# DLRM tower on one Trainium2 core: product factors read from PSUM, one field moved from one-hot to gather, and the z and top layers run over pairs of tiles

## The diff under test

- Five fields, not six, are picked by one-hot; field 25 is now gathered, so a tile needs 21 indirect DMAs.
- VectorE copies each tile of `emb` into two PSUM banks (`near`), and every product of fields reads one factor from there and the other from `emb` in SBUF.
- z and the top layers run once per unit, the units being tiles 0, 1-2, 3-4, 5-6 and 7, with 256 columns for a pair. T, TP and `across` exist once, twice as wide.
- z1 comes behind z2, both in one PSUM bank, and ScalarE takes z when both are done.
- ScalarE fills `mov` with all 26 fields at once, after the last transpose of the tile. Within a pair the fills for the second tile stand inside `take_t`, from evacuation 8 of the first tile on.

```diff
-PICKED = (4, 6, 13, 14, 24, 25)
-PICK0 = HALF
+PICKED = (4, 6, 13, 14, 24)
+PICK0 = HALF + 1
 PICK1 = PICK0 + len(PICKED)
...
-V_AFTER = ((0, 1), (2, 3), (4, 5), (6, 7), (8,), ())
+V_AFTER = ((0, 1), (2, 3), (4, 5), (6, 7), (8,))
 
 TOP3_AT = 3
-Z1_AT = 12
 TILES = B // P
+UNITS = ((0,), (1, 2), (3, 4), (5, 6), (7,))
+PB = 2 * P
...
-        tmem = [sb(f"T{n}", [P, TPAIR * P]) for n in range(2)]
-        T = [m[:].rearrange("r (c b) -> r c b", b=P) for m in tmem]
-        TP = [sb(f"TP{n}", [P, len(PAIRED), P]) for n in range(2)]
-        hot = tmem[0][:, 0:RING * B // 2].bitcast(BF16).rearrange("p (s b) -> p s b", b=B)
-        table = tmem[1][0:PICK_ROWS, 0:n_pick * SLICES * K].rearrange("p (s k) -> p s k", k=K)
-        parts = tmem[1][0:PICK_ROWS, n_pick * SLICES * K:n_pick * SLICES * K * 5 // 2].bitcast(BF16).rearrange(
+        tmem = sb("T", [P, TPAIR * PB])
+        T = tmem[:].rearrange("r (c b) -> r c b", b=PB)
+        TP = sb("TP", [P, len(PAIRED), PB])
...
-        zps = [bank(f"zps{n}") for n in range(2)]
-        mps = [bank(f"mps{n}") for n in range(2)]
-        pick_bank = [(zps + mps)[i % 4] for i in range(n_pick)]
+        z_bank, m_bank = bank("z_bank"), bank("m_bank")
+        near = [bank(f"near{n}") for n in range(2)]
+        zps = [z_bank[:, s * PB:(s + 1) * PB] for s in range(2)]
+        mps = [m_bank[:, 0:PB], z_bank[:, 0:PB]]
+        yps = m_bank[0:1, 0:PB]
+        pick_bank = [([z_bank, m_bank] + near)[i % 4] for i in range(n_pick)]
...
+            def bring_near(n, s):
+
+                dve.wait_ge(turned[0], n + 1)
+                if s:
+                    dve.wait_ge(turned[1], n + 1)
+                    dve.wait_ge(turned[2], n + 1)
+                if n == 0:
+                    dve.wait_ge(pick_ready, n_pick if s else 3)
+                nc.vector.tensor_copy(
+                    near[s][:, 0:2 * U_HALF * HALF].rearrange("p (u f) -> p u f", f=HALF),
+                    emb[:, n * 2 * U_HALF:(n + 1) * 2 * U_HALF, s * HALF:(s + 1) * HALF]).then_inc(near_ready[s], 1)
+
...
-                dve.wait_ge(turned[(0, 0, 1, 2)[g]], n + 1)
-                if g == 1 and n == 0:
-                    dve.wait_ge(pick_ready, n_pick)
+                s = min(g, 1)
+                dve.wait_ge(near_ready[s], n + 1)
                 u = (2 * n + h) * U_HALF
                 e = emb[:, u:u + U_HALF, :]
+                x = near[s][:, h * U_HALF * HALF:(h + 1) * U_HALF * HALF].rearrange("p (u f) -> p u f", f=HALF)
+                o = s * HALF
...
-                        e[:, :, p0:p0 + np_].unsqueeze(3).to_broadcast(shape),
+                        x[:, :, p0 - o:p0 - o + np_].unsqueeze(3).to_broadcast(shape),
...
-                            q[:, :, row:row + w], e[:, :, p0 + p:p0 + p + 1].to_broadcast([P, U_HALF, w]),
+                            q[:, :, row:row + w], x[:, :, p0 + p - o:p0 + p + 1 - o].to_broadcast([P, U_HALF, w]),
...
-                for g in range(len(TURNS)):
-                    turn(n, g)
-                    if g == 0:
-                        products(n, 0, 0)
-                        products(n, 1, 0)
-                    else:
-                        products(n, g + 1, 0)
+                turn(n, 0)
+                bring_near(n, 0)
+                products(n, 0, 0)
+                turn(n, 1)
+                turn(n, 2)
+                bring_near(n, 1)
+                for g in range(1, 4):
+                    products(n, g, 0)
...
-            def fill_mov(n, h, first):
-
-                if first:
-
+            def fill_mov(n, h, g):
+
+                if g == 0:
                     act.wait_ge(turned[0], n + 1)
-
+                    act.wait_ge(turned[-1], n + 1)
                     act.wait_ge(half_used[h], n + 1)
-                else:
-
-                    act.wait_ge(turned[-1], n + 1)
-                f0, f1 = (0, HALF) if first else (HALF, F)
                 u = (2 * n + h) * U_HALF
-                for g in range(FOUR):
-                    last = nc.scalar.copy(mov[h][g * K:(g + 1) * K, :, g, 1 + f0:1 + f1],
-                                          emb[g * K:(g + 1) * K, u:u + U_HALF, f0:f1])
-                if not first:
+                last = nc.scalar.copy(mov[h][g * K:(g + 1) * K, :, g, 1:1 + F], emb[g * K:(g + 1) * K, u:u + U_HALF, :])
+                if g == FOUR - 1:
                     last.then_inc(mov_ready[h], 1)
 
-            def take_t(n, before=None):
-
-                par = n % 2
+            def take_t(n, before=None, fill_last=False, fill_next=False):
+
+                at = [n in unit and unit.index(n) for unit in UNITS if n in unit][0] * P
...
+                    if fill_last and k % 2 == 0 and k < 2 * FOUR:
+                        fill_mov(n, 1, k // 2)
+                    if fill_next and k % 2 == 0 and k >= 2 * FOUR:
+                        fill_mov(n + 1, 0, k // 2 - FOUR)
+
+            def take_z(i, w):
 
                 for s in range(2):
-                    act.wait_ge(z_full, 2 * n + (s + 1))
-                    nc.scalar.activation(z[:, s, :], zps[s][:, 0:P], ACT.Identity,
+                    act.wait_ge(z_full, 2 * i + 2)
+                    nc.scalar.activation(z[:, s, 0:w], zps[s][:, 0:w], ACT.Identity,
                                          bias=cin_bk[:, s:s + 1]).then_inc(z_ready, 1)
 
-            def take_h1(n):
-                if n == 0:
...
-            for n in range(TILES - 1):
-                take_t(n, n - 1 if n else None)
-                for h in range(2):
-                    fill_mov(n + 1, h, True)
-                take_z(n)
-                take_h1(n)
-                fill_mov(n + 1, 0, False)
-                take_h2(n)
-                fill_mov(n + 1, 1, False)
-            take_t(TILES - 1, TILES - 2)
-            take_z(TILES - 1)
-            take_h1(TILES - 1)
-            take_h2(TILES - 1)
-            take_y(TILES - 1)
-            act.wait_ge(h_ready, 7 * TILES)
+                for g in range(FOUR):
+                    fill_mov(0, h, g)
+
+            for i, unit in enumerate(UNITS):
+                w, after = len(unit) * P, unit[-1] + 1
+                for n in unit:
+                    take_t(n, i - 1 if i and n == unit[0] else None, fill_last=n != unit[0], fill_next=n != unit[-1])
+                if after < TILES:
+                    for g in range(FOUR):
+                        fill_mov(after, 0, g)
+                take_z(i, w)
+                take_h1(i, w)
+                if after < TILES:
+                    for g in range(FOUR):
+                        fill_mov(after, 1, g)
+                take_h2(i, w)
+            take_y(len(UNITS) - 1)
...
-            def make_z(n):
-                par = n % 2
+            def make_z(i, w):
+                n = UNITS[i][-1]
+                if i:
+                    pe.wait_ge(h_ready, 7 * i - 1)
                 for c in range(2):
 
                     for bk in (c, c + 2):
                         pe.wait_ge(tps_free[bk], 4 * n + 5)
                     pe.wait_ge(v_ready, c + 1)
                     for n2, (j, col) in enumerate(Z2[c]):
-                        if c == 1 and n2 == Z1_AT:
-                            make_z1(n)
                         v = (V0[c] + j) * H
-                        moving = T[par][0:RN[c], col, :] if col < TPAIR else TP[par][0:RN[c], col - TPAIR, :]
-                        last = nc.tensor.matmul(zps[1][:, 0:P], V[0:RN[c], v:v + H], moving,
+                        moving = T[0:RN[c], col, 0:w] if col < TPAIR else TP[0:RN[c], col - TPAIR, 0:w]
+                        last = nc.tensor.matmul(zps[1][:, 0:w], V[0:RN[c], v:v + H], moving,
                                                 start=(c == 0 and n2 == 0), stop=(c == 1 and n2 == len(Z2[1]) - 1))
                 last.then_inc(z_full, 1)
-
-            def make_z1(n):
-
-                par = n % 2
-                if n:
-
-                    pe.wait_ge(h_ready, 7 * n)
-                nc.tensor.matmul(zps[0][:, 0:P], small["z1a"][0:RN[0], 0:H], T[par][0:RN[0], TONE[0], :],
+                make_z1(i, w)
+
+            def make_z1(i, w):
+
+                nc.tensor.matmul(zps[0][:, 0:w], small["z1a"][0:RN[0], 0:H], T[0:RN[0], TONE[0], 0:w],
                                  start=True, stop=False)
-                pe.wait_ge(across_ready[par], (n // 2 + 1) * (16 * len(XQ)))
+                pe.wait_ge(across_ready, (i + 1) * (16 * len(XQ)))
                 m = XQ[0][1] * HALF
-                nc.tensor.matmul(zps[0][:, 0:P], small["xa"][0:m, 0:H], across[par][0:m, :], start=False, stop=False)
-                nc.tensor.matmul(zps[0][:, 0:P], small["z1a"][0:RN[1], H:], T[par][0:RN[1], TONE[1], :],
+                nc.tensor.matmul(zps[0][:, 0:w], small["xa"][0:m, 0:H], across[0:m, 0:w], start=False, stop=False)
+                nc.tensor.matmul(zps[0][:, 0:w], small["z1a"][0:RN[1], H:], T[0:RN[1], TONE[1], 0:w],
                                  start=False, stop=True).then_inc(z_full, 1)
...
```

(133 more changed lines are left out.)

10 lines of the change are left out of this document (4 added, 6 removed).

## The computation

```python
def _cin_layer(x_prev, x0, W, b):
    return jnp.einsum('bik,bjk,hij->bhk', x_prev, x0, W) + b[None, :, None]
x1 = _cin_layer(e, e, W1, b1)        # e: 1024 x 26 x 32
x2 = _cin_layer(x1, e, W2, b2)
z = jnp.sum(jnp.concatenate([x1, x2], axis=1), axis=-1)   # 1024 x 256
h = jnp.concatenate([z, dense_ctx], axis=1)
h = jnp.maximum(h @ W_top1 + b_top1, 0.0)                 # 512
h = jnp.maximum(h @ W_top2 + b_top2, 0.0)                 # 256
y = h @ W_top3                                            # 1
```

## Where the time went without the edit

| | |
|---|---|
| median of 3 runs | 295.68 us (293.19 to 296.27) |
| the profiled execution: its time, its span | 295.52 us, 293.7 us |
| PE (matmul) busy | 265.4 us, 90% of the span |
| POOL (GpSimd) busy | 192.6 us, 66% |
| ACT (ScalarE) busy | 161.8 us, 55% |
| DVE (VectorE) busy | 157.6 us, 54% |
| mean granted TensorE clock | 0.971 of full speed |

### Its profile

One profiled execution on the slowest core, in us unless ns is written; L12 is line 12 of the kernel. 1 busy time (PEld: TensorE's weight loads), 2 busy tenths in 40 slices (PEclk: granted clock), 3 DMA queues, 4 the chain that ended last, 5 costly groups with the idle time before them and its releaser, 6 DMA issues.

```text
span 293.7 us, 6564 instructions
## 1 busy us (share of the span) xinstructions
PE 265.4 (90%) x2546; PEld 241.3 (82%) x2546; DVE 157.6 (54%) x603; ACT 161.8 (55%) x497; POOL 192.6 (66%) x168
## 2 busy tenths in 40 slices
PE   0993999749846999999999999999999999989997
PEld 0441576649856999999999999999999999989996
DVE  7009976995999966904570547064707641671000
ACT  3452434195602876486738666764867386647613
POOL 5778712787888777877787778787877777700000
PEclk9998999968959999999999999999999999999999
DMA  7997763994010000100100020002001100200010
GB/s 250 242 298 191 176 183 69 327 421 153 9 30 9 15 11 16 33 17 14 25 21 15 12 37 10 16 15 35 13 13 25 26 15 13 37 3 2 0 26 1
DMA packets 20304, 20.73 MB, mean 71 GB/s; under 512 B 3768, under 2 KB 18724, under 8 KB 19505
## 3 DMA queue, kind: packets, MB, share of 16 engines
q1 hardware_dynamic: 14407, 11.48, 14.0%
q0 software_dynamic: 5696, 7.22, 9.4%
q10 hardware_dynamic: 170, 1.61, 1.9%
HBM read 15.08 MB, written 5.22 MB: 69 GB/s over the span
## 4 chain that ended last, share of the span: by engine, by line
PE 71%; DMA 11%; ACT 7%; DVE 7%; SPq 2%; issue 2%; DVEq 0%; ACTq 0%
PE tps L763 35%; PE zps L782 16%; DMA w<-in_top1d 5%; PE tps L711 5%; PE tps L814 3%; DVE V L533 3%; ACT mov L581 3%; PE zps L725 3%; PE tps L735 3%; ACT late L625 3%; DMA udram<-scratch 2%; PE mps L725 2%; DMA w<-in_w 2%; PE zps L832 1%; SPq L321 1%
## 5 line engine op out<-in xcount | busy, mean ns | idle before, releaser
L352 POOL DMA_INDIRECT rows<-in_tbl,idx x160 | 187.8, 1174 | 51.1 <-issue 48.5
L763 PE MATMUL tps<-mov,prod 128*127 128x112 f32 (+1 forms) x1024 | 119.3, 278 | 4.9 <-ACT mov L581 4.1
L763 PEld LDWEIGHTS tps<-mov,prod 128*127 128x127 f32 (+1 forms) x1024 | 116.7, 194 | 8.1 <-issue 5.9
L601 ACT COPY T<-tps 127x272 f32<-127x272 f32 (+1 forms) x128 | 46.2, 366 | 37.4 <-PE tps L763 31.8
L782 PE MATMUL zps<-T,V 127*128 127x128 f32 (+1 forms) x464 | 56.9, 282 | 7.2 <-DVE V L535 4.5
L782 PEld LDWEIGHTS zps<-T,V 127*128 127x128 f32 (+1 forms) x464 | 55.2, 198 | 7.5 <-issue 7.5
L446 DVE STREAM_TRANSPOSE emb<-rows 128x416 f32<-128x416 f32 (+2 forms) x24 | 13.7, 584 | 81.5 <-DMA rows<-in_tbl,idx 81.5
L581 ACT COPY mov<-emb 32x208 f32<-32x208 f32 x128 | 47.6, 372 | 14.7 <-DVE emb L446 13.2
L474 DVE TENSOR_TENSOR prod<-emb 128x32 f32<-128x32 f32 (+4 forms) x320 | 43.0, 205 | 0.0
L466 DVE TENSOR_TENSOR prod<-emb 128x640 f32<-128x640 f32 (+4 forms) x80 | 38.6, 519 | 0.0
L711 PE MATMUL tps<-w,w1f 128*128 128x512 f32 (+3 forms) x48 | 20.4, 587 | 11.7 <-DMA w<-in_w 6.9
(11 more groups left out here) (52 smaller groups left out, 150.0 us busy)
## 6 DMA issues: line engine op xcount, KB each, us to landing
udram<-scratch SPq DMA_DIRECT2D x22, 169.0 KB
rows<-in_tbl,idx POOLq DMA_INDIRECT x160, 2.4
w<-in_w SPq DMA_DIRECT2D x2, 832.0 KB, 6.0
late<-pids_dram ACTq DMA_DIRECT2D x1, 1536.0 KB, 11.0
late<-in_top SPq DMA_DIRECT2D x1, 1028.0 KB, 10.1
small<-in_small SPq DMA_DIRECT2D x1, 793.5 KB, 14.0
T<-in_tbl SPq DMA_DIRECT2D x6, 125.0 KB
cross<-T SPq DMA_DIRECT2D x8, 84.5 KB
```

The source lines that it names most:

```text
L352: nc.gpsimd.indirect_dma_start(out=rows[par][:, f * K:(f + 1) * K], out_offset=None, in_=tables[f], in_offset=bass.IndirectOffsetOnAxis(ap ...
L601: last = nc.scalar.copy(dst[:, :, :, u0:u0 + EVAC], src)
L763: last = nc.tensor.matmul(tps[bk][0:RN[c], v * w:(v + 1) * w], prod[h][:, u, R0[c]:R0[c] + RN[c]], mov[h][:, u, :, :], start=True, stop=True)
```

## Expected

TensorE alone would end about 4 us earlier, but GpSimd's gathers bring tile 6 at about 221.5 us; 5.4, 14.6, 15.3, 8, 29.6 and 0.5 behind it sum to 295, device time 297 us, range 291 to 308.

## Measured

Run time went up by 0.82%.

The changed kernel takes 297.53 us (median of 7 runs, 296.43 to 299.6), the kernel before 295.6 us beside it (7 runs, 293.19 to 297.28). The ratio is 1.0082, 95% interval 1.0048 to 1.0115: slower by 0.8%. The profiled execution of the changed kernel has a span of 296.9 us against 293.7; it took 298.99 us, 1.5 us above the median, where that of the kernel before (295.52) lies at its median. An execution more than 1.5% above the fastest of its kernel is left out of the ratios.

A forecast was written before the change was run, and what follows sets the result against it.

The forecast's parts named there:

- three outcomes: Kernel time against before: faster by over 1% 0.27, within 1% 0.35, slower by over 1% 0.38.
- what held tile 6: Gathers on GpSimd set when tile 6 is transposed, about 221.5 us; the new order wants it near 216.
- 10 us of disturbance: Gathers up to tile 6: V sums and the dense split on VectorE still disturb them, about 10 us.
- The steps behind tile 6: After tile 6's transpose: evacuations and fills 5.4, products 14.6, z 15.3, top layers 8, tile 7 29.6 plus 0.5 us.
- TensorE's saving by pairs: z and top layers: a 256-column pass takes 0.218 us, so one pair saves under 1 us.
- pairs ask for gathers before they are there: Within a pair, ScalarE stops mid-evacuation until the second tile is transposed, so gathers are wanted earlier.
- The pick that goes: At the start, one one-hot pick fewer takes away 2.7 us of TensorE.
- The PSUM factor frees GpSimd: Gathers beside products: one factor from PSUM removes most of the hold (2.55 us a gather, 1.25 undisturbed).
- the opposite case: PSUM reads don't free GpSimd: gathers near 1.4 us, tile 6 at about 236, end near 311 us.
- the rival: Strongest, slower rival: PSUM reads don't free GpSimd; tile 6 at about 236, kernel ends near 311 us.

## Review

### Why the prediction was right in its number and wrong in one of its steps

**The main cause.** The changed kernel is 0.8% slower (297.53 against 295.6 us) because ScalarE waits, twice over, for transposes that VectorE holds back behind products. Inside each pair, ScalarE stops its evacuations until the second tile's last transpose; that stands on VectorE behind products that wait for TensorE. Two tiles take 54.6 to 55.2 us; with the transposes moved ahead of the products, the second and third pair take 53.09 us. At tile 0 ScalarE fills `mov` of tile 1 ahead of its evacuation of z, and the fill waits for transposes that stand behind products: from V to the evacuation it takes 7.3 us, with the transposes early 4.7. This eats 2.6 of the 4.1 us by which V is ready earlier. In the profiled execution a low TensorE clock ate the other 1.5, and it lies 1.5 us above the median. With tile 1 at 100.1 us, where two kernels of the same order up to there have it, my estimate for the median is 2.2 us lost in the pairs, 0.8 behind them and 1.4 gained at the start: 1.6 us slower, against 1.9 measured. With the early transposes everywhere the kernel took 293.63 us, with units of one tile in place of pairs 293.78, with both 291.38, 1.2% faster than before.

**The forecast.** It said 297 us, 291 to 308, and 297.53 was measured. The sum to the end of the span was 295 us; the profiled execution has 296.9, and the one at the median time 295.3. Its largest part hung on one time, tile 6 being transposed at about 221.5 us, and that was 222.9 in the trace. Of the three outcomes it gave the largest chance, 0.38, to slower by over 1%; what came, within 1%, had 0.35.

**The step that failed** is what held tile 6. The forecast let the gathers set its time: 123 of them from 55.2 us on at 1.25 us, 10 us of disturbance, 2.5 us for landing and transpose. Number, pace and disturbance were right: the 123 gathers took from 50.5 to 213.9 us, 163.4 us where 164 were reckoned. The start was 4.7 us too late, since the gathers of V, which go out first, went at 45.2 us in place of 49.4. With about 2.3 us to land, the data was there near 216, before the 219.6 at which TensorE released the product buffer, and from then on it was VectorE's list that decided. Tile 6 was late by VectorE's order, a cause that the forecast didn't have; that the two came out within 1.4 us is chance. Two runs show it: with the sixth field picked again, so 20 gathers a tile, the pairs still take 54.4 to 54.9 us; with the transposes early, the second and third pair get 1.9 and 2.1 us faster at 21 gathers.

**The steps behind tile 6** held. Rest of the evacuations and fills: 6.0 us (5.4 forecast); products of tile 6: 14.8 (14.6); z of the pair: 15.2 (15.3); top layers with the evacuation of z: 7.7 (8); tile 7 to the end: 30.3 (29.6 plus 0.5).

**TensorE's saving by pairs** was right, and small as said: a pass of 256 columns takes 0.216 us (0.218 forecast), and two tiles take 53.09 us as a pair without stalls against 54.06 alone, so 1.0 us saved.

**That pairs ask for gathers before they are there** was right at one place, the first pair, and only once VectorE's order was mended: then tile 2's gathers land at 110.2 us, and the pair takes 58.6 us where the others take 53.1. In the changed kernel the wait for VectorE's order, to 113 us, covers it.

**The pick that goes** was sized 2.7 us of TensorE. V came 4.1 us earlier; with the pick put back V came 2.3 us later (kernel 299.53 us, with a ratio that overlaps the changed kernel's). The miss was to count this as gained: the stage from V to the start of tile 1 takes 11.4 to 11.5 us in three kernels with the changed order there and 8.9 with early transposes, where it took 8.7 before. In the profiled execution it took 13.0, as TensorE's clock was granted at 0.70 over 96 to 100 us and 16 passes took 2.73 us in place of 2.05, and so tile 1 started at 101.7 us, as before (101.5).

**The PSUM factor frees GpSimd.** Right, and more fully than forecast: beside the products every gather takes 0.94 or 0.95 us, and GpSimd ends at 240 us in place of 257 with eight gathers more. The price of the opposite case was close too: with both factors in SBUF the lower two of four executions took 312.4 us, where the rival said 311 (its tile 6, at 236, came at 243 in the profiled execution, one of the upper two). Reading PSUM cost VectorE nothing that shows: the products take 512 and 191 ns on average where they took 519 and 205, and each of the two copies to PSUM that a tile needs takes 0.59 us. The Trainium skill, SBUF — State Buffer, "Who interferes with whom", says that a VectorE instruction with two SBUF inputs contends with GpSimd's reads, and one with at most one SBUF input, outside the two-port modes, doesn't. The traces agree, in that among the products holds are seen beside the first kind alone: 7.42 us for one gather, where all took 0.94 or 0.95 beside the second. But not each one beside the first kind is held, as the 0.94 us of the gather just before it shows. The section also infers that `tensor_tensor` leaves the making of descriptors alone; the 7.42 us of an indirect DMA beside nothing but `tensor_tensor` and one copy of 0.28 us speaks against that (the same copies stand in the changed kernel and hold nothing), and the measurement decides.

**What stays open:** with the early transposes in the pairs alone, ten runs spread from 292.6 to 296.7 us in two groups, and the median (295.34) says less than the profiled pairs (tile 7 starts 5.8 us earlier there than in the changed kernel, 1.6 of it at tile 1 already). The clock granted around tile 0 differs from one profiled execution to the next and is a candidate that wasn't tested. Why V was ready 1.6 us earlier in the execution with all transposes early isn't known. The 0.8 us that the rest behind the start of tile 7 takes longer wasn't looked into. And whether filling `mov` in two parts around z and the top layers, as before, would mend tile 0 as well as the early transposes do wasn't tried.

### What to carry to other kernels

Put work whose inputs are there ahead of work that waits for a buffer: two transposes with their data at hand stood behind waiting products, and another engine waited for them in the middle of evacuations that TensorE needed. A time saved ahead of a stage counts only if every input of that stage comes earlier, so follow the second latest too. Compare the times of the events on the way with the forecast, not the end alone, since an end can come out right by a wrong cause. And before a time of one profiled execution is called a cost of the order of work, see where that execution lies among the others and what clock it was granted: here 1.5 us of a 3.2 us longer span were the clock's.

### What the runs showed of the hardware

- Beside VectorE products with two SBUF factors an indirect DMA on GpSimd could take 7.42 us in place of 0.94, held over some 35 VectorE instructions, until the run of products had ended; others were held for 3.73 and 4.05 us and let go while products ran on, and the one just before the longest took 0.94. With one factor in PSUM all took 0.94 or 0.95. The sums and products on V (2.3 to 2.7 us each) still held them to 2.0 to 3.0 us.
- The fp32 passes of 128 columns take 0.112 us (6.27/56) and those of 256 columns 0.216 us (13.85/64), so that wider tiles save only some 4% of a pass where TensorE is already busy all the time. A pass of 112 columns takes 0.112 us too (10.78/96).
